# Self-attention in a new order of work, with ScalarE taking the maximum in every second step

**Trace summary.** One profiled execution on the slowest core, in us unless ns is written; L12 is line 12 of the kernel. 1 busy time (PEld: TensorE's weight loads), 2 busy tenths in 40 slices (PEclk: granted clock), 3 DMA queues, 4 the chain that ended last, 5 costly groups with the idle time before them and its releaser, 6 DMA issues. The chain is left out here.

```text
span 1059.7 us, 15457 instructions
## 1 busy us (share of the span) xinstructions
PE 970.2 (92%) x5240; PEld 794.1 (75%) x5240; DVE 608.1 (57%) x1008; ACT 397.1 (37%) x1046; POOL 451.7 (43%) x429
## 2 busy tenths in 40 slices
PE   5487887777699999999999999999999989999998
PEld 5365666555588888888888888888888768888787
DVE  4565555555377667666676766676667683333201
ACT  2254434445225334353353343443433544333200
POOL 5555454566438246265264453552642422222100
PEclk9698989888899999999999999999999999999999
DMA  5010000102202012021021020120200102222001
GB/s 183 3 39 1 1 1 1 40 3 59 90 1 82 18 31 61 10 59 40 0 69 30 10 79 10 30 69 0 69 20 1 30 11 60 79 69 66 17 30 40
DMA packets 50953, 40.07 MB, mean 38 GB/s; under 512 B 4096, under 2 KB 42112, under 8 KB 50912
## 3 DMA queue, kind: packets, MB, share of 16 engines
q1 hardware_dynamic: 50528, 38.48, 12.2%
q0 software_dynamic: 384, 1.05, 0.3%
HBM read 37.43 MB, written 2.10 MB: 37 GB/s over the span
## 5 line engine op out<-in xcount | busy, mean ns | idle before, releaser
L698 PE MATMUL bank<-hsT_hl,cross_wqkv_hl 128*128 128x512 f32 x768 | 187.6, 394 | 0.0
L698 PE MATMUL bank<-cross_wo_hl,cross_outT_hl 128*128 128x512 f32 x768 | 186.7, 391 | 1.1 <-POOL cross_wo_hl L692 0.6
L698 PEld LDWEIGHTS bank<-cross_wo_hl,cross_outT_hl 128*128 128x128 f32 x768 | 142.9, 188 | 31.6 <-POOL cross_wo_hl L692 1.7
L698 PEld LDWEIGHTS bank<-hsT_hl,cross_wqkv_hl 128*128 128x128 f32 x768 | 141.9, 188 | 28.4
L872 POOL TENSOR_TENSOR cross_qT<-rotated,rotated_other_half 128x512 f32<-128x512 f32 x64 | 82.7, 1293 | 158.9 <-DVE rotated_other_half L914 158.5
L1012 ACT ACTIVATE cross_scores<-cross_scores,cross_negmax 128x128 f32<-128x128 f32 x256 | 99.8, 391 | 127.5 <-DVE cross_negmax L950 127.5
L698 PE MATMUL bank<-hsT_hl,ff_gate_upT_hl 128*128 128x512 f32 (+1 forms) x528 | 122.9, 395 | 2.7 <-DVE ff_gate_upT_hl L1214 2.7
L698 PEld LDWEIGHTS bank<-hsT_hl,ff_gate_upT_hl 128*128 128x128 f32 (+1 forms) x528 | 99.3, 188 | 25.5 <-DVE ff_gate_upT_hl L1214 3.1
L194 POOL TENSOR_TENSOR self_scores<-self_scores,self_negmax 128x512 f32<-128x512 f32 x64 | 68.9, 1076 | 98.8 <-DVE self_negmax L344 98.6
L698 PE MATMUL bank<-ctxT_hl,cross_wqkv_hl 128*128 128x512 f32 x384 | 94.3, 394 | 1.1 <-PEq L79 1.1
L912 DVE TENSOR_TENSOR rotated<-bank,cosT 128x512 f32<-128x512 f32 x80 | 55.2, 690 | 69.2 <-PE bank L698 68.6
(11 more groups left out here) (132 smaller groups left out, 1587.1 us busy)
## 6 DMA issues: line engine op xcount, KB each, us to landing
staged_rows<-in_wq SPq DMA_DIRECT2D x32, 256.0 KB, 2.8
staged_rows<-in_wo SPq DMA_DIRECT2D x32, 256.0 KB, 2.6
staged_rows<-in_wg SPq DMA_DIRECT2D x10, 256.0 KB, 2.8
staged_rows<-in_wu SPq DMA_DIRECT2D x10, 256.0 KB, 2.8
staged_rows<-in_wd SPq DMA_DIRECT2D x10, 256.0 KB, 2.7
staged_rows<-in_ctx SPq DMA_DIRECT2D x4, 512.0 KB, 3.9
staged_rows<-in_wk SPq DMA_DIRECT2D x8, 256.0 KB, 3.0
staged_rows<-in_wv SPq DMA_DIRECT2D x8, 256.0 KB, 3.1
```

The costliest lines, as they stand in the source:

```text
L698: i = nc.tensor.matmul(out, stationary[:, a], moving[:, b], start=(first and k == 0), stop=(last and k == 2))
```

**Old kernel.**

| | before |
|---|---|
| time, median of 3 runs | 1059.59 us (1057.03 to 1060.97) |
| the profiled execution | 1061.48 us, span 1059.7 us |
| granted TensorE clock, mean | 0.959 |
| busy over the span | PE 970.2, DVE 608.1, ACT 397.1, POOL 451.7 us |
| GpSimd's addition of the maximum, L194 | x64, 68.9 us, mean 1076 ns |
| ScalarE's exponential, L472 | x64, 40.4 us, mean 631 ns |
| bias add and maximum on DVE, L341 and L344 | x64 each, mean 686 ns each |

**Task.**

```python
def _L0_attn_ref(hidden_states, Wq, Wkv, Wo):
    ...
    scale = HEAD_DIM ** (-0.5)
    q = (hidden_states @ Wq).reshape(b, s, NUM_HEADS, HEAD_DIM)
    kv = hidden_states @ Wkv
    k, v = (kv[..., :HEAD_DIM], kv[..., HEAD_DIM:])
    scores = jnp.einsum('bqhd,bkd->bhqk', q, k) * scale
    ...
    bias = slopes[:, None, None] * (pos[None, None, :] - pos[None, :, None]).astype(jnp.float32)
    causal = pos[None, :] <= pos[:, None]
    scores = jnp.where(causal[None, None], scores + bias[None], -jnp.inf)
    attn = jax.nn.softmax(scores, axis=-1)
    out = jnp.einsum('bhqk,bkd->bqhd', attn, v).reshape(b, s, h)
    return out @ Wo
...
x = x + _L0_attn_ref(_layernorm(x, axis=-1), L0_attn_Wq, L0_attn_Wkv, L0_attn_Wo)
x = x + _L0_xattn_ref(_layernorm(x, axis=-1), ctx_4096, ctx_4096, pos_BxS2, mask_BxSxS2_ik0, L0_xattn_Wq, ...)
x = x + _L0_ffn_ref(_layernorm(x, axis=-1), L0_ffn_W_gate, L0_ffn_W_up, L0_ffn_W_down)
```

**Change tried.** Self-attention gets another order of work on all engines. In even steps GpSimd still adds the maximum to the scores; in odd steps ScalarE takes it as the bias of four exponentials, one for each head. The output product of sequence b-1 moves from steps 6 and 7 of sequence b to steps 1 and 3 of b+1, and many transposes and copies move by a step. The statistics and the normalisation of the first sequences are spread over steps, the ALiBi bias moves from GpSimd to ScalarE, the position tables are fetched in sequences 1 to 4, and half of the context's low parts and the mask's conversion go to other places on DVE.

```diff
+BIAS_DVE = 16
...
-            sp.dma_start(x[:, 2:SEQS, :], io["x"][2:SEQS].rearrange("b p d -> p b d")).then_inc(sem["x_rest"], 16)
+            sp.dma_start(x[:, 2:4, :], io["x"][2:4].rearrange("b p d -> p b d")).then_inc(sem["x_third"], 16)
+            sp.dma_start(x[:, 4:SEQS, :], io["x"][4:SEQS].rearrange("b p d -> p b d")).then_inc(sem["x_rest"], 16)
...
             rstd_of_x(1, 2, 2)
-            pool.wait_ge(sem["rel_loaded"], 16)
-            for h in range(BIAS_DVE, HEADS):
-                nc.gpsimd.tensor_scalar(bias[:, h, :], rel[:], slopes[h], None, ALU.mult).then_inc(sem["bias"], 1)
-                if h == 16:
-                    pool.wait_ge(sem["head_of_row_loaded"], 16)
-                    keys_by_head(0)
+            pool.wait_ge(sem["head_of_row_loaded"], 16)
+            keys_by_head(0, 0)
+            keys_by_head(0, 1)
+            rstd_of_x(2, 4, 3)
+            centre_x(2)
+            scale_x(2)
             for b in range(SEQS):
                 for s in range(STEPS):
-                    below_max(STEPS * b + s)
+                    if s == 4 and b < SEQS - 1:
+                        keys_by_head(b + 1, 0)
...
+                    if s % 2 == 0:
+                        below_max(STEPS * b + s)
                     if b == 0 and s == 0:
-                        rstd_of_x(2, SEQS, 3)
-                    if s == 0 and b < SEQS - 1:
-                        keys_by_head(b + 1)
-                    if s == 2 and 2 <= b:
-                        hs_of(b - 2)
-                    if b == 0 and s < 2:
-                        xn_of(2 + s)
-                    if b in (1, 3) and s in (4, 6):
...
+                    if 1 <= b <= HALF and s < 2:
+                        i = 2 * (b - 1) + s
+                        if i == 0:
+                            pool.wait_ge(sem["pos_loaded"], 16)
+                            pool.wait_ge(sem["wq1_low"], 4)
+                        nc.gpsimd.indirect_dma_start(
+                            tables(i), None, io["rope"], bass.IndirectOffsetOnAxis(ap=pos[:, i:i + 1].bitcast(mybir.dt.uint32), axis=0),
+                        ).then_inc(sem["tables_loaded"], 16)
...
-            pool.wait_ge(sem["pos_loaded"], 16)
-            pool.wait_ge(sem["wq1_low"], 4)
-            for b in range(SEQS):
-                nc.gpsimd.indirect_dma_start(
-                    tables(b), None, io["rope"], bass.IndirectOffsetOnAxis(ap=pos[:, b:b + 1].bitcast(mybir.dt.uint32), axis=0),
-                ).then_inc(sem["tables_loaded"], 16)
...
-                    if b == 0 and s == 0:
-                        q_low(0, 1, G[0])
-                        dve.wait_ge(sem["x_rest"], 16)
-                        for c in (2, 3, 4):
-                            stats_of_x(c)
-                    if b == 0 and s == 1:
-                        for c in (5, 6, 7):
-                            stats_of_x(c)
-                    if b == 0 and s == 2:
-                        dve.wait_ge(sem["wo1_high"], 1)
-                        nc.vector.tensor_tensor(wo[:, 1], wo_rows, wo[:, 0].bitcast(F32), ALU.subtract).then_inc(sem["wo1_low"], 1)
-                    if s == 0 and b >= 2:
-                        add_output(b - 2)
+                    elif s == 3:
+                        hs_low(b - 3)
+                    if b == 0:
+                        if s == 0:
+                            q_low(0, 1, 0, G[0])
+                        if s == 1:
+                            q_low(0, 1, 1, G[0])
+                        if s in (2, 3, 5, 6):
+                            dve.wait_ge(sem["x_rest"], 16)
+                            stats_of_x(4 + (2, 3, 5, 6).index(s))
...
                     if s == 1 and b >= 1:
                         normalise(b - 1, 0)
-                    if s == 1 and 2 <= b < SEQS:
-                        stats_of_x1(b - 2)
-                    if s == 4 and b >= 1:
+                    if s == 3 and b >= 2:
+                        add_output(b - 2)
+                    if s == 5 and b >= 1:
                         normalise(b - 1, 1)
-                    if s == 4 and 2 <= b < SEQS:
-                        hs_low(b - 2)
-                    if s == 6 and b >= 1:
+                    if s == 7 and b >= 1:
...
+            for h in range(BIAS_DVE, HEADS):
+                nc.scalar.activation(bias[:, h, :], rel[:], ACT.Copy, scale=slopes[h]).then_inc(sem["bias_act"], 1)
+                if h == BIAS_DVE + 7:
                     k_high(0)
...
+                    if scores:
+                        if s % 2 == 0:
+                            act.wait_ge(sem["shifted1"], n // 2 + 1)
+                            e = nc.scalar.activation(S[:, n % RING], S[:, n % RING], ACT.Exp)
+                        else:
+                            act.wait_ge(sem["max1"], n + 1)
+                            for h in range(QUAD):
+                                e = nc.scalar.activation(S[:, n % RING, h, :], S[:, n % RING, h, :], ACT.Exp, bias=negmax[:, n % RING, h:h + 1])
+                        e.then_inc(sem["exp1"], 1)
...
+                    if s == 0 and b >= 1:
+                        out_back(b - 1, 0)
+                    if s == 1 and b >= 2:
+                        if b >= SEQS - 1:
+                            pe.wait_ge(sem["x1"], b - 2)
+                        elif b % 2 == 1:
+                            pe.wait_ge(sem["kv_copied"], b // 2 + 2)
+                        else:
+                            pe.wait_ge(sem["q_low"], 2 * b + 4)
+                        out_product(b - 2, (0, 1))
+                    if s == 2 and b >= 3:
+                        pe.wait_ge(sem["hs"], b - 2)
+                        pe.wait_ge(sem["attnT_low"], b - 1)
+                        transpose4(G[1], hs, "hs_transposed")
+                    if s == 4 and b % 2 == 0 and b < SEQS - 2:
+                        if b == 0:
+                            pe.wait_ge(sem["q_low"], 4)
+                        else:
+                            pe.wait_ge(sem["x1"], b - 1)
+                        xn_transposes(b + 3, G[0])
+                    if s == 5 and b >= 1:
+                        out_back(b - 1, 1)
+                    if s == 5 and b % 2 == 1 and b < SEQS - 2:
+                        q_product((b + 1) // 2, 0, 1, G[1])
+                    if s == 7 and b >= 1:
+                        if b >= SEQS - 2:
+                            pe.wait_ge(sem["hs_low"], b - 2)
+                        elif b % 2 == 1:
+                            pe.wait_ge(sem["q_low"], 2 * b + 4)
+                        else:
+                            pe.wait_ge(sem["xnT_low"], b + 3)
+                        pe.wait_ge(sem["attn"], 2 * b)
+                        transpose4(G[1], attn, "attn_transposed")
+                    if s == 7 and b % 2 == 1 and b < SEQS - 2:
+                        q_product((b + 1) // 2, 1, 1, G[0])
...
+                    if s == 3 and b >= 2:
+                        out_product(b - 2, (2, 3))
...
-                    if s == 6 and b >= 1:
-                        if b == 1:
-                            pe.wait_ge(sem["wo1_low"], 1)
-                        if b % 2 == 0 and b < SEQS - 2:
-                            pe.wait_ge(sem["kv_copied"], b // 2 + 2)
-                        elif b % 2 == 1 and b < SEQS - 2:
-                            pe.wait_ge(sem["q_low"], b + 3)
-                        else:
-                            pe.wait_ge(sem["x1"], b - 1)
-                        out_product(b - 1, (0, 1))
-                    if s == 7 and b >= 1:
-                        out_product(b - 1, (2, 3))
 
             for b in range(SEQS + 1):
                 body(b)
+            pe.wait_ge(sem["x1"], SEQS - 1)
+            out_product(SEQS - 1, (0, 1))
+            out_product(SEQS - 1, (2, 3))
```

More of the change, by code:

```diff
@@ L133, in _ @@
             sp.dma_start(m["cap"][:].bitcast(I32), io["mask"].rearrange("b q k -> q b k")).then_inc(sem["mask_loaded"], 16)
-            sp.wait_ge(sem["wo1_low"], 1)
+            sp.wait_ge(sem["wo1_low"], 2)
             for i, c in enumerate(CTX_ORDER):
                 if i >= 2:
-                    sp.wait_ge(sem["ctx_low"], i - 1)
+                    sp.wait_ge(sem[f"ctx_low{i % 2}"], 1)
                 sp.dma_start(ctx_rows[i % 2], io["ctx"].rearrange("(t p) k -> p t k", p=P)[:, :, 2 * c * P:2 * (c + 1) * P]).then_inc(sem[f"ctx_loaded{i % 2}"], 16)
-            sp.wait_ge(sem["ctx_low"], HALF)
+            for k in range(2):
+                sp.wait_ge(sem[f"ctx_low{k}"], 2)
             for i, j in enumerate(FIRST_PIECES):
@@ L179, in hs_of, with keys_by_head @@
                 nc.gpsimd.tensor_tensor(hs[:], hs[:], rstd[:, 1:2].to_broadcast([P, DM]), ALU.mult).then_inc(sem["hs"], 1)
-            def keys_by_head(c):
+            def keys_by_head(c, part):
                 pool.wait_ge(sem["kv_copied"], c // 2 + 1)
@@ L186, in keys_by_head @@
                     pool.wait_ge(sem["scores1"], STEPS * (c - 1))
[L187 to L190, removed]
```

(169 more changed lines are left out.)

113 lines of the change are left out of this document (44 added, 69 removed).

**After the run.** New time over old: 0.9207, so faster.

The kernel after takes 974.96 us (median of 4 runs, 972.43 to 975.86) against 1058.31 us before: ratio 0.9207, 95% interval 0.9178 to 0.9235. The forecast was 1024 us, 1007 to 1044; the gain is 83 us where 36 were forecast. The profiled execution spans 973.0 us, 86.7 less than before.

A forecast was written before the change was run, and what follows sets the result against it. The prediction held that TensorE's waits in a fixed order of work, with no engine saturated, bound self-attention. Savings of 12 + 18 + 6 = 36 us off 1059.6 gave 1024 us, range 1007 to 1044.

The forecast's parts named there:

- TensorE's waits in a fixed order, and no busy engine, bound self-attention: First 284 us: no engine saturated; TensorE, the fullest, busy 21.27 of 27 us, is held by waits in fixed order.
- The ramp: Between first and second exponential ScalarE waits 11.71 us for late GpSimd; spreading its work and moving the bias saves about 12 us.
- The end: End of self-attention: the 5.95 us wait for the position tables goes, as they are loaded early; 6 us saved.
- The middle: Some seven sequences idle 5.7 us per 27 us, 40 us in all; moved output product and shorter chain save half, 18 us.
- the shorter chain of every second step: In the middle, every second step loses a GpSimd pass and a handover; counted within the 18 us, no separate size.
- ScalarE pays its longer exponentials from idle time: Four exponentials, 1.56 us, replace one of 0.63 us, 32 times: 30 us on ScalarE, busy 10.76 of 27 us, absorbed.
- The rival, banks freed late behind the four exponentials: Exponentials and moved copies delay copies freeing TensorE's banks; 32 steps each lose 0.93 us or more: 1066 us; slower: 0.04.

**Why the prediction had the direction and missed the size.**

The forecast of 1024 us took 36 us off: 12 for the start of the steps, 18 for their middle, 6 for the end of self-attention. The kernel took 974.96 us, 83 us less than before.

The main cause: the new order gives each operand time to be made before TensorE asks for it, so that TensorE's idle time in the 64 steps falls from 58.2 to 7.0 us. Its granted clock there rises from 0.63 and 0.89 to 0.94 and 1.00 (start and rest of the steps), which shortens its busy time by another 20.7 us. With the new order and GpSimd's pass in every step the kernel took 975.52 us, the same as the full change; with the exponentials alone changed in the old order it took 1056.28 us, the same as before.

- **That TensorE's waits in a fixed order, and no busy engine, bound self-attention:** right. VectorE is now busy 110.27 of the last 134.4 us of the steps, and in all steps TensorE waited for it 0.3 us.
- **The ramp (the first steps, in which GpSimd was late behind statistics and normalisation), 12 us:** under-sized. From the first to the fourth addition of the bias it went from 21.9 us (30.03 to 51.94) to 6.5 us (24.75 to 31.22): 15.4 us. The steps begin 5.3 us earlier besides, which had no term in the sum: TensorE no longer waits 4.1 us for the low part of the query weights. The spreading of statistics and of GpSimd's work alone, in the old order, gave 5.5 us (1052.32 us).
- **The end (from the last exponentials to cross-attention), 6 us:** right. The wait of 5.9 us for the tables is gone, and the stretch from the last addition of the bias to cross-attention is 6.7 us shorter.
- **The middle, 18 us:** this is the step that failed. From the fourth to the last addition of the bias it went from 209.1 to 151.5 us: 57.6 us. Two errors are in it. The first is the size: the forecast found 40 us of idle time here, rightly (the trace has 42.6), and said "I take half of it" with no row behind it (half would be 20, too, not 18). TensorE's idle time went from 42.6 to 4.7 us: 37.9 us, nearly all of it. The second is a term left out: the sum counted idle time only, though the forecast quoted the granted clock of 0.87. Busy time fell by the other 19.7 us, from 166.6 to 146.8, as the clock rose from 0.89 to 1.00. The room was in a row that the forecast had read itself: a step without interference took 1.85 us against 3.7 on average, and it takes 2.54 on average now.
- **Part of the middle's gain was given to the shorter chain of every second step:** wrong. It gives nothing measurable. An exponential is needed two steps after its scores, which is 5.1 us at the new pace (162.7 / 64 x 2), while bias, maximum, GpSimd's pass and exponential take 0.69 + 0.69 + 1.04 + 0.63 = 3.05 us.
- **That ScalarE pays its longer exponentials from idle time:** right; four of them ran in 1.28 us together, less than the 1.56 us of the sum, and the time did not change.
- **The rival, banks freed late behind the four exponentials:** it did not happen. TensorE's waits for copied exponentials are 2.7 us in total.

Which handover is worth what depends on what it is put into. In the new order, taking the copied output back two steps earlier cost 23.9 us (998.83 us); its profiled execution is 20.9 us longer, 16.5 of it idle time, nearly all waits for the copy, and 4.4 more busy time at a lower clock (950.0 against 945.6). The first half of the output product at the end of its own sequence cost 12.5 us (987.45 us), TensorE's side work behind the transposes in each step 5.4 us (980.4 us). In the old order, three edits together (the ramp spread, the output product one step later, the copied output made one instruction earlier) gave only 16.1 us (1041.7 us), and the mean clock was 0.966 (0.959 to 0.968 in runs of the kernel before). The remaining parts, the other transposes, the query product in four parts, the separate steps of GpSimd's normalisation, the ALiBi bias on ScalarE and the early fetch of the tables, were not tried one by one; how the remainder divides among them is open.

That a busy TensorE is no measure of work was there to be read. The Trainium skill, "Trainium Kernel Development and Optimization", section "Performance Expectations", calls matmul busy time a bad metric for how close a kernel is to its limit, and the busy share of weight loads a good one. This case agrees in the first: matmul busy time was already 92% of the span, and yet the span fell by 8%, with 24.6 us out of the busy time itself. The share of the weight loads was lower, 75%, and rose to 80%.

**What to carry to other kernels.**

Where several engines run a fixed order and the fullest one waits, list its waits by producer, and place each taking so many steps after its making that the maker's own queue fits between. One step is not always enough: with the output product one step later, 6.3 of 19.5 us of waits for its operand stayed, and a copy that stands behind an exponential and is taken in the next step was waited for in each sequence (15.7 us); taken three steps after, never. Look at the maker's own order, not at the step's number: a copy "one step earlier" had passed one instruction. Price a change that mends nearly all handovers as all of the idle time in reach, with the busy time at a lowered clock on top; price one that mends a few by less than the waits it takes away: the output product one step later took 13.2 us off its wait and gave 8.9 us (1048.91 us). A shortened chain is worth nothing where its result is asked for later than it was ready already.

**What was not expected of the hardware.**

Idle time in front of a burst can cost more than its length, but not each time. With the copied output taken back two steps earlier, the four transposes behind a wait of 2.28 us took 1.12 us against 0.60 us where nothing was waited for, and the granted clock of the steps was 0.95 in place of 1.00; the two levels are 1.2 and 2.4 GHz. In the 4 to 5 us behind the eight waits for this copy the granted clock was 0.60 to 0.66 five times and 1.00 three times: 0.64 behind a wait of 1.86 us and 1.00 behind one of 1.87. So the length of one wait does not settle it; what else does is not shown here. Short waits cost no clock in another run: with TensorE's side work behind the transposes (980.4 us), 23 waits of at most 1.0 us (10.3 us in all) left the clock at 0.998 and the busy time at 943.0 us, 2.6 less than with the full change.

The Trainium skill, "TensorE: Matmul & The Clock Gate", section "HAM oscillation — how this bites in real kernels", describes a loop with a wait on a DMA of some 3 to 5 us in each round: TensorE falls back to half its clock in the wait and starts the next burst cold. This trace agrees in kind, with waits for ScalarE and VectorE that are shorter, but the low clock followed five of the eight waits only.

The clock did not come back in proportion to what was mended. With one to three edits in the old order the profiled mean clock was 0.965 to 0.969, next to 0.959 to 0.968 for the kernel before; with the whole order it was 0.996, and one late copy put back gave 0.988.
